# Scores of a cross-attention from a transposed, unnormalised copy of the context

**Trace summary.** How to read it: one execution, slowest core, us unless ns; L and a number is a source line. 1 busy time by engine, 2 the same in 40 slices (tenths; PEclk the granted TensorE clock), 3 DMA queues, 4 the chain that set the end, 5 groups by cost and what they waited for, 6 DMA issues and landing times.

```text
span 1594.3 us, 22904 instructions
## 1 busy us (share of the span) xinstructions
PE 1552.9 (97%) x7926; PEld 1264.1 (79%) x7926; DVE 1368.9 (86%) x2589; ACT 1147.5 (72%) x1482; POOL 701.4 (44%) x708
## 2 busy tenths in 40 slices
PE   7999999999999999999999999999999999999996
PEld 6877888887878878877888888878788787878875
DVE  6888988979889798897989989798897988978785
ACT  5676787777777777777767877777777767777663
POOL 4544533455433555434445334544345444344212
PEclk9999999999999999999999999999999999999998
DMA  3111110011110011110111000111100101100000
GB/s 127 58 38 35 38 35 16 25 37 38 35 40 16 21 38 35 39 35 2 38 37 38 35 24 17 37 38 35 39 27 11 38 35 40 35 3 16 17 1 4
DMA packets 21109, 50.72 MB, mean 32 GB/s; under 512 B 4185, under 2 KB 12674, under 8 KB 20610
## 3 DMA queue, kind: packets, MB, share of 16 engines
q1 hardware_dynamic: 20994, 49.25, 9.4%
HBM read 47.95 MB, written 1.17 MB: 31 GB/s over the span
## 4 chain that ended last, share of the span: by engine, by line
PE 75%; DVE 12%; ACT 8%; issue 5%; DMA 0%; POOL 0%; POOLq 0%; ACTq 0%; DVEq 0%
PE out_ps L1366 27%; PE score_ps L1366 27%; DVE p_lo L981 5%; PE bank_a L1561 4%; ACT p_hi L776 3%; PE bank_b L1442 2%; PE bank_a L1630 2%; PE bank_b L1550 2%; DVE q_lo L1032 1%; DVE expo L1236 1%; ACT L899 1%; ACT L839 1%; ACT q_hi L845 1%; DVE att_sum L1039 1%; PE bank_a L1569 1%
## 5 line engine op out<-in xcount | busy, mean ns | idle before, releaser
L899 ACT ACTIVATE expo<-score_ps 128x1024 f32<-128x1024 f32 (+1 forms) x416 | 427.9, 1029 | 261.7 <-PE score_ps L1366 258.8
L981 DVE TENSOR_TENSOR p_lo<-expo,p_hi 128x1024 fp32r<-128x1024 f32 (+1 forms) x416 | 547.9, 1317 | 16.9 <-ACT p_hi L776 16.1
L776 ACT CAST p_hi<-expo 128x1024 fp32r<-128x1024 f32 (+1 forms) x416 | 434.3, 1044 | 47.8 <-DVE expo L1236 35.7
L1236 DVE TENSOR_SCALAR expo<-expo 128x1024 f32<-128x1024 f32 (+1 forms) x416 | 332.9, 800 | 91.1 <-ACT expo L899 91.0
L289 POOL TENSOR_SCALAR ctx<-ctx,neg_mean,rstd 128x127 f32<-128x127 f32 (+1 forms) x416 | 330.5, 808 | 3.7
L1366 PE MATMUL score_ps<-q_hi,xt_hi 128*128 128x512 f32 x830 | 295.4, 437 | 0.0
L1366 PE MATMUL out_ps<-p_hi,xh_hi 128*128 128x512 f32 (+1 forms) x832 | 263.7, 398 | 14.2 <-DVE p_lo L981 9.8
L1366 PE MATMUL score_ps<-q_lo,xt_hi 128*128 128x512 f32 x830 | 259.4, 394 | 0.0
L1366 PE MATMUL out_ps<-p_lo,xh_hi 128*128 128x512 f32 (+1 forms) x832 | 258.1, 391 | 0.0
L1366 PE MATMUL score_ps<-q_hi,xt_lo 128*128 128x512 f32 x830 | 258.0, 392 | 0.0
L1366 PE MATMUL out_ps<-p_hi,xh_lo 128*128 128x512 f32 (+1 forms) x832 | 257.2, 390 | 0.0
(11 more groups left out here) (331 smaller groups left out, 1871.2 us busy)
## 6 DMA issues: line engine op xcount, KB each, us to landing
ctx<-in_ctx SPq DMA_DIRECT2D x32, 768.0 KB
shared<-recip_row SPq DMA_DIRECT2D x30, 512.0 KB, 3.6
kept_sb<-in_kept SPq DMA_DIRECT2D x1, 1412.0 KB, 5.9
shared<-in_project SPq DMA_DIRECT2D x1, 1090.0 KB, 5.1
ctx<-in_ctx SPq DMA_DIRECT2D x32, 32.5 KB
xq<-in_x SPq DMA_DIRECT2D x16, 64.0 KB, 4.4
kept_sb<-in_values SPq DMA_DIRECT2D x1, 1024.0 KB, 9.0
res<-in_x SPq DMA_DIRECT2D x16, 64.0 KB, 4.1
```

Source lines behind the costliest of these rows:

```text
L776: nc.scalar.copy(p_hi[i % P_BUFFERS][0:m, :], e_buffer(parity, i)[0:m, :]).then_inc(p_hi_ready, 1)
L899: nc.scalar.activation(e_buffer(it.parity, i)[0:m, :], score_ps[i % 2][0:m, :], ACT.Exp).then_inc(exp_ready, 1)
L981: nc.vector.tensor_tensor(p_lo[k][0:m, :], e_buffer(parity, i)[0:m, :], p_hi[k][0:m, :].bitcast(f32), ALU.subtract).then_inc(p_lo_ready, 1)
L1236: nc.vector.tensor_scalar(e, e, float(np.exp(-CLIP)), float(np.exp(CLIP)), ALU.max, ALU.min).then_inc(clipped, 1)
```

**Old kernel.**

- time, median of 3 runs (lowest to highest): 1594.57 us (1593.91 to 1597.84)
- profiled execution: time, span: 1596.07 us, 1594.3 us
- mean granted TensorE clock: 0.996
- busy: TensorE, VectorE, ScalarE, GpSimd: 97%, 86%, 72%, 44%
- DMA: 50.72 MB, mean 32 GB/s
- chain that ended last: TensorE 75%, VectorE 12%, ScalarE 8%, issue 5%

**Computes.**

```python
# 32 batches: x is (64, 128), ctx is (1601, 128); 16 heads of 64
lat = layernorm(layernorm(x));  c = layernorm(ctx)          # over the 128 features
q = lat @ Wq;  k, v = split(c @ Wkv)
attn = softmax(clip(q @ k.T / 8, -11, 11))
x = x + (attn @ v) @ Wo + bo
x = x + self_attention(layernorm(x))                        # causal, rotary, 16 heads on 4
x = x + experts(x)                                          # top 1 of 8
```

**Modification.** From the second pair on, the host's layout gives the context a second time, transposed (features on partitions, tokens along a partition in the order partition, tile), and its feature 0 once more as a row. The kernel loads features 1 to 127 into the former second context buffer, in two transfers of 112 and 15 partitions, broadcasts feature 0 over the same partitions, and GpSimd subtracts it in place. ScalarE and VectorE split the result, which they read with a stride of 13 elements, into xt_hi and xt_lo. Partition 0 of it holds each token's standard deviation, which GpSimd forms and a transfer brings there. The exponential multiplies the scores by the token's reciprocal deviation. The folded keys have their mean taken off once. All normalised contexts but that of batch 1 now share the first buffer, and statistics, normalising and rounding are moved to other steps. The value projection of the self-attention writes four products of 64 rows where it wrote two with the latents doubled.

```diff
-XT1_SLOTS = (3, 4, 5, 6)
-XT0_SLOTS = (14, 15, 16, 17)
+SUB1_SLOTS, SUB0_SLOTS = (6, 10, 12, 13), (17, 19, 21, 23)
+LOW1_SLOTS, LOW0_SLOTS = (8, 13, 14, 15), (19, 21, 23, 25)
...
-STATS0 = {0: (0, 3), 1: (3, 4), 4: (4, 8), 6: (8, 10), 7: (10, 13)}
-STATS1 = {12: (0, 2), 13: (2, 5), 14: (5, 8), 18: (8, 10), 19: (10, 13)}
-AGGR0, AGGR1 = 8, 20
-NORM0, NORM1 = (9, 10, 12, 13), (20, 21, 23, 24)
+STATS0, AGGR0, NORM0 = {8: (0, 5), 9: (5, 8), 10: (8, 13)}, 12, (12, 13, 14, 16)
+STATS1, STATS1_NEXT, AGGR1_NEXT, NORM1_NEXT = {23: (0, 3), 25: (3, 5)}, {0: (5, 13)}, 1, (1, 2, 3, 3)
...
+        xraw = ctx[1][:, :, :].rearrange("p t d -> p (t d)")
+        xraw_tiles = xraw.rearrange("p (n t) -> p t n", t=TILES)
+        def home(B):
+            return int(B == 1)
...
+        def load_raw(sp, B):
+            for on in (slice(16, 128), slice(1, 16)):
+                sp.dma_start(xraw[on, :], ctx_t[bass.ds(B, 1), on, :].rearrange("o d c -> d (o c)")).then_inc(xraw_in, 16)
...
+            sp.dma_start(xraw[0:1, :].rearrange("o (n t) -> o n t", t=TILES), std[:, :]).then_inc(xraw_in, 16)
...
+            for on in (slice(16, 128), slice(1, 16)):
+                sp.dma_start(x0[on, 0:cols.stop - cols.start],
+                             ctx_0[B, cols].partition_broadcast(on.stop - on.start)).then_inc(x0_in, 16)
...
+            nc.gpsimd.tensor_tensor(raw, raw, x0[:, 0:t * n].rearrange("p (t n) -> p t n", t=t), ALU.subtract).then_inc(sub_ready, 1)
...
+                    nc.scalar.copy(hi, raw).then_inc(xt_hi_ready, 1)
...
+                    nc.vector.tensor_tensor(lo, raw, hi.bitcast(f32), ALU.subtract).then_inc(xt_lo_ready, 1)
...
-                    if it.tiles and i == (8 if it.first else 3):
+                    if it.tiles and i == (8 if it.first else 5):
                         high_xh(2 * p + 1, 1)
...
-                            nc.scalar.activation(e_buffer(it.parity, i)[0:m, :], score_ps[i % 2][0:m, :], ACT.Exp).then_inc(exp_ready, 1)
+                            scale = rstd[(2 * p + b) % 4][0:m, t:t + 1] if p > 0 else 1.0
+                            nc.scalar.activation(e_buffer(it.parity, i)[0:m, :], score_ps[i % 2][0:m, :], ACT.Exp, scale=scale).then_inc(exp_ready, 1)
...
-                        if it.prep and i in XT0_SLOTS:
-                            k = XT0_SLOTS.index(i)
-                            transpose_context(it, f"xt0_{k}", 2 * n, 0, k)
...
                         for b in range(2):
-                            last = nc.tensor.matmul(bank_a[:, 256 * b:256 * b + 256], h_twice[:, b, :, :].rearrange("p two n -> p (two n)"), wv,
-                                                    start=True, stop=True)
+                            for half in range(2):
+                                on = slice(64 * half, 64 * half + 64)
+                                last = nc.tensor.matmul(bank_a[on, 128 * b:128 * b + 128], h_t[0][:, b * TOKENS:(b + 1) * TOKENS],
+                                                        of_heads[:, :, half, :], start=True, stop=True)
```

More of the change, by code:

```diff
@@ L66 @@
 B_BACK = [(1, "pt1"), (2, "pv1"), (10, "hot"), (12, "w2")]
[L67 to L71, removed]
-STATS0 = {0: (0, 3), 1: (3, 4), 4: (4, 8), 6: (8, 10), 7: (10, 13)}
-STATS1 = {12: (0, 2), 13: (2, 5), 14: (5, 8), 18: (8, 10), 19: (10, 13)}
-AGGR0, AGGR1 = 8, 20
-NORM0, NORM1 = (9, 10, 12, 13), (20, 21, 23, 24)
+A_PREP = [(slot, f"qp{r}") for r, slot in enumerate(QP_SLOTS) if r in QP_BANK_A]
+B_PREP = [(Z_SLOT, "zt")] + [(slot, f"qp{r}") for r, slot in enumerate(QP_SLOTS) if r not in QP_BANK_A]
+STATS0, AGGR0, NORM0 = {8: (0, 5), 9: (5, 8), 10: (8, 13)}, 12, (12, 13, 14, 16)
+STATS1, STATS1_NEXT, AGGR1_NEXT, NORM1_NEXT = {23: (0, 3), 25: (3, 5)}, {0: (5, 13)}, 1, (1, 2, 3, 3)
 A_FIRST = ([(3, "wv0"), (5, "n0"), (6, "n2"), (7, "b1")] + [(slot, f"xt1_{r}") for r, slot in enumerate((8, 9, 10, 11))])
@@ L113, in __init__ @@
         self.order_b, self.base_b = self.uses(B_FIRST, [(back, B_BACK, 2, PAIRS), (front, B_FRONT, 1, PAIRS),
-                                                        (tiles and not self.first, B_TILES, 1, PAIRS - 1), (prep, B_PREP, 0, PAIRS - 1)])
+                                                        (prep, B_PREP, 0, PAIRS - 1)])
     def uses(self, first, parts):
@@ L182, in perceiver_kernel @@
         var_eps = sb("var_eps", [128, TILES])
-        rstd = sb("rstd", [128, TILES])
+        rstd = [sb(f"rstd{i}", [128, TILES]) for i in range(4)]
+        std = sb("std", [128, TILES])
+        x0 = sb("x0", [128, 512])
         xq = sb("xq", [128, DIM])
-        zf = sb("zf", [128, DIM])
         zt = sb("zt", [128, PT])
@@ L223, in settle, with round_of, load_context @@
             engine.nop(nofuse=True)
-        def load_context(sp, b, n):
-            src = ctx_in[bass.ds(2 * n + b, 1), :, :]
+        xraw = ctx[1][:, :, :].rearrange("p t d -> p (t d)")
+        xraw_tiles = xraw.rearrange("p (n t) -> p t n", t=TILES)
+        def home(B):
+            return int(B == 1)
+        def round_of(r, *tensors):
+            tiles, n = tiles_of(r), 128 if r < ROUNDS - 1 else TAIL
+            return [x[:, tiles.start:tiles.stop, 0:n] for x in tensors]
+        def load_context(sp, B):
+            b = home(B)
+            src = ctx_in[bass.ds(B, 1), :, :]
             sp.dma_start(ctx[b][:, 0:FULL, :],
@@ L246, in latent_stats, with row_sums @@
             nc.vector.tensor_scalar(z_ve[:, :], z_mv[:, 1:2], 1.0 + EPS, EPS * EPS, ALU.mult, ALU.add).then_inc(z_stats_ready, 1)
-        def row_sums(dve, b, n, first, end):
+        def row_sums(dve, B, first, end):
+            b = home(B)
             if first == 0:
-                dve.wait_ge(ctx_loaded[b], 32 * n + 32)
+                dve.wait_ge(ctx_loaded[b], 32 * max(B, 1))
             for t in range(first, end):
@@ L619, in iteration @@
                                      x_pairs[bass.ds(r, 1), :, :].rearrange("o t d -> t (o d)")).then_inc(res_in, 16)
-                        reciprocals(2 * r + 1, 1)
-                    if it.prep:
-                        context_free(1, p)
-                        load_context(sp, 1, n)
+                        next_x0(B1, 0)
+                        sp.wait_ge(xt_lo_ready, ROUNDS * (B1 - 2))
+                        settle(sp)
+                        load_raw(sp, B1)
+                        load_deviations(sp, B1)
+                        sums_down(2 * r + 1, 1)
+                    if it.front:
+                        reciprocals(2 * r + 1)
+                        next_x0(B1, 1)
+                    if it.prep:
+                        context_free(B1 if it.front else 0)
+                        load_context(sp, B0)
+                    if it.first:
+                        sp.wait_ge(b_drained, it.b("n3"))
+                        settle(sp)
+                        sp.dma_start(kept_sb[:, :], kept).then_inc(kept_in, 16)
+                    if it.front:
+                        next_x0(B1, 2)
+                        next_x0(B1, 3)
                     if it.back:
@@ L627, in iteration @@
                         sp.dma_start(out_pairs[bass.ds(s, 1), :, :].rearrange("o t d -> t (o d)"), y_out[:, :]).then_inc(stored, 16)
-                    if it.tiles and p < LAST:
-                        reciprocals(2 * p, 0)
+                    if it.prep:
+                        next_x0(B0, 0)
+                        if it.first:
+                            context_free(1)
+                        else:
+                            sp.wait_ge(xt_lo_ready, ROUNDS * (B0 - 2))
+                            settle(sp)
+                        load_raw(sp, B0)
+                        load_deviations(sp, B0)
+                    if it.tiles and p < LAST:
+                        sums_down(2 * p, 0)
+                    if it.prep:
+                        next_x0(B0, 1)
+                    if it.tiles and p < LAST:
+                        reciprocals(2 * p)
+                    if it.prep:
+                        next_x0(B0, 2)
+                        context_free(B0)
+                        load_context(sp, B0 + 1)
+                        next_x0(B0, 3)
                 def tail():
@@ L681, in iteration @@
                             nc.gpsimd.tensor_tensor(odd, rope[2], rope[3], ALU.add).then_inc(rope_odd_ready, 1)
+                        if it.front and i in SUB1_SLOTS:
+                            subtract_x0(pool, 2 * p + 1, SUB1_SLOTS.index(i))
                         if it.prep and i in it.norm0:
-                            normalise(pool, 2 * n, 0, it.norm0.index(i))
+                            normalise(pool, 2 * n, it.norm0.index(i))
                         if it.tiles and p < LAST and i == 20:
                             divide_out(2 * p, 0)
-                        if it.prep and i in NORM1:
-                            normalise(pool, 2 * n + 1, 1, NORM1.index(i))
+                        if it.prep and i in SUB0_SLOTS:
+                            subtract_x0(pool, 2 * n, SUB0_SLOTS.index(i))
```

(64 more changed lines are left out.)

138 lines of the change are left out of this document (84 added, 54 removed).

**Predicted.** TensorE was taken to set the pace; 26 transposes of 0.11 us saved 2.9 us a pair, less about 1 us for local jams, so 15 x 1.9 = 28 us net, from 1594.6 to 1566 us, range 1546 to 1612 us.

**Outcome.** Run time went up by 13.7%.

The changed kernel takes 1813.34 us (median of 4 runs, 1810.52 to 1816.13) against 1594.24 us for the kernel before on the same chip: a ratio of 1.1365, 95% interval 1.1349 to 1.1382, 219.1 us slower. The profiled execution has a span of 1811.6 us and a mean granted TensorE clock of 0.965.

The account below looks back on a forecast made before the run.

Parts of the forecast that it names:

- The dropped transposes: On TensorE: 26 transposes of 0.11 us fewer in each of 15 pairs, 2.9 us a pair, 43 us in all.
- the 0.11 us: On TensorE: time of one transpose, from 0.44 us for a round taken as four context transposes.
- VectorE's added work: On VectorE: half of GpSimd's eight subtractions a pair each slow one operation by 0.8 us, 3.2 us a pair.
- Local jams should give back about 1 us: Across engines in each pair: jams take about 1 of the 2.9 us saved, leaving 15 x 1.9 = 28 us net.
- VectorE's average, 88.6 us: On VectorE: busy time a pair after the change, 85.4 us before plus 3.2 us; said to fit on average.
- TensorE's floor, 93.7 us: On TensorE: least time of a pair after the change, against 96.62 us before.
- the 2.9 us hoped for: On TensorE: saving a pair from 26 dropped transposes of 0.11 us, before local jams.
- The way to a slower end: Shared context buffer: ScalarE or VectorE waits 5 us a pair, adding 32 us, 1626 us; slower in all 0.26.
- The loads: On the load queues: nearly empty, so the loads were counted as nothing.

**Why the prediction was wrong.**

The forecast was 1566 us, faster by 28 us; the measured time is 1813.3 us, slower by 219 us, far outside the range of 1546 to 1612 us.

**Main cause, shown by leaving work out.** GpSimd became part of the path, in two ways. The first is its normalising. VectorE's statistics, GpSimd's power and normalising, ScalarE's and VectorE's rounding and the next load work on the one buffer of normalised contexts one after the other, twice a pair, and GpSimd's instructions run in order with the subtractions of feature 0 and the rotary products in the same queue. With the normalising left out from batch 2 on the time fell from 1813.3 to 1710.7 us, while VectorE's busy time did not fall (1515.0 to 1528.7 us): these 103 us were waiting, not VectorE's work. The second is its subtraction of feature 0, beside which operations of VectorE take longer. With the subtraction alone cut to one column the time fell by 63 us, to 1750.4 us, and VectorE's busy time by 85 us; with the normalising already left out, where GpSimd had 0% of the chain that ended last, the same cut gave 88 us and took 106 us off VectorE's busy time, to 1622.5 us. Together that is 191 of the 219 us. That it is the shared buffer that leaves the normalising so few steps is read from the program and not shown: no run gave a second buffer back, and only one other placement of the steps was tried.

**The dropped transposes: the count held, the gain could not be taken.** The step was that 26 transposes of 0.11 us leave each pair and give 43 us, as TensorE sets the pace. The row behind the 0.11 us was misread: the round between the two products at 784.84 and 786.66 us is one of four transposes of the attention weights (L1612). A round of the context (L1442) takes as long in the same chain of the kernel before, so the size stands:

```profile
786.22 0.44 PE bank_b L1612 x4
...
793.92 0.44 PE bank_b L1442 x4
```

TensorE did lose the context's rounds, but no longer sets the pace: its weight loads wait 163.9 us for p_lo where they waited 26.6 us. With normalising and subtraction both out of the way the kernel is still 28.7 us slower than before (1622.5 against 1593.9 us), so even then none of the 43 us showed. TensorE's busy time in that run, at the clock of before (0.997), was 27.0 us shorter than before (1525.9 against 1552.9 us).

**VectorE's added work: mis-sized.** The step was 4 x 0.8 = 3.2 us a pair from operations that meet one of GpSimd's eight subtractions of feature 0. Measured were 8.9 us (93.98 against 85.05 us), though a subtraction was as long as estimated (1.53 us on average against 1.5). Meetings were dearer and more: xh_lo, which I had not counted, rose from 1.88 to 3.05 us on average, the rotary product from 0.83 to 2.12 us. And the strided reads, which I had priced as the reads from PSUM were, cost by themselves: xt_lo took 1.08 us without a meeting (0.69 us before), ScalarE's xt_hi 1.12 us (0.59 us before).

**"Local jams should give back about 1 us": the step that failed.** I compared VectorE's average, 88.6 us, with TensorE's floor, 93.7 us, and took what fits on average as nearly free. Measured in its place: a pair lost 14.4 us and the 2.9 us hoped for, 17.3 us in all where 1 us had been allowed. The averages did not show the serial chain that crosses the engines: GpSimd was busy only 57.34 us of a pair's 111.02 and stood 24.9 us of it waiting for VectorE's statistics, and VectorE's share of the span fell from 86% to 84%.

**The way to a slower end was named, with a price too low.** It said that ScalarE or VectorE might stand in order for a late GpSimd by 5 us a pair, 1626 us, a time that the stated range, with its end at 1612 us, did not even hold. The trace has ScalarE standing 10.8 us a pair and VectorE 3.4 us at the rotary product. Nor are these waits a price: with ScalarE's wait removed by letting the rounding read other data, only 35 us came back (1777.9 us), since the rotary product, the next load and the subtraction stand behind the same chain and the normalising itself took longer (1026 against 853 ns an instruction); with the rounding moved two and three steps later, only 13 us (1800.1 us), since a late subtraction took its place, its load of feature 0 standing behind a context load that waits for the rounding.

**What held.** The loads count for little: DMA has 0% of the chain that ended last at twice the bytes (50.7 to 100.7 MB), although the loads of feature 0 kept GpSimd waiting 105.8 us in all. What the remaining 28.7 us and the lost 43 us are made of was not measured apart; the strided reads on VectorE and ScalarE and the scaled exponential are the candidates. With normalising and subtraction both out TensorE's weight loads still waited 96.9 us for p_lo, against 26.6 us before.

**What to carry to other kernels.**

Before moving work off the limiting engine, draw the chain that the new buffers impose, engine by engine, and compare its length with the steps between producer and consumer; a busy share of 44% doesn't say that an in-order engine is free to be waited for. Giving a buffer to a new tenant is part of the price: what was double-buffered becomes a serial loop (here read from the program, not tested by itself). And when a wait is removed and the time hardly moves, look for the next user of the same producer before dropping the theory: here removing ScalarE's wait gave 35 us back, and leaving out the producer's work 103 us.

**What the runs showed of the hardware.**

**VectorE and GpSimd stood for each other when both worked on SBUF tensors.** p_lo began at 978.52 us beside a subtraction that ended at 977.64 + 2.35 = 979.99 us, and ended at 981.07 us, 1.08 us after it: this fits its standing until then and running at its usual length of 1.21 us or a little less. GpSimd stands too: its two scalings of the head outputs took 5.13 us in this stretch and 2.98 us in another, and four instructions of its normalising took 4.37 us from 905.88 us on, beside p_lo and the clip, where nine took 4.01 us from 912.95 us on, beside only small operations of VectorE. Not every meeting costs VectorE: p_lo beside that normalising, at 906.00 us, kept 1.22 us. The clip, which reads one SBUF tensor, can be held as well: 1.70 us at 919.70 us beside the scalings, 0.68 us with nothing of GpSimd beside it. An operation that reads PSUM kept its length: in the kernel before, xt_lo took 0.68 us beside GpSimd's rotary product of 750.00 to 751.89 us, and 0.69 us on average.

```profile
750.37 0.68 DVE L1000 TENSOR_TENSOR xt_lo<-bank_a,xt_hi 128x512 fp32r<-128x512 f32 x1
```

The Trainium skill, "SBUF — State Buffer", section "Who interferes with whom", says that the two engines share a port pair as an exclusive lock, and that a VectorE instruction with two SBUF inputs contends with a GpSimd instruction that reads SBUF; the trace agrees for p_lo beside the subtraction (2.55 against 1.21 us). Had I counted by that rule, xh_lo and qk would have been in the sum.

**A stride of 13 elements costs on both engines.** ScalarE's copy of 128x512 took 1118 ns strided from SBUF, 591 ns from PSUM; VectorE's subtraction 1083 ns against 688 ns. The source changed too, but contiguous reads of SBUF don't cost this: xh_hi, 828 ns for 768 elements and 941 ns for 896, points to about 600 ns for 512 on ScalarE, and p_lo (1.21 us for 1024) and xh_lo (1.88 us for 1664) point to about 670 ns on VectorE (both estimates along a straight line).

**A scale for each partition costs the exponential 88 ns**: 1117 ns against 1029 ns. The Trainium skill, "ScalarE: Activation LUTs", section "What ACT_TABLE_LOAD costs", gives about 93 ns for each such operand; the trace agrees.

**TensorE's clock fell in some of the waits.** The mean granted clock was 0.965 (0.996 before). From 988 to 992 us TensorE was busy 1.83 us and the clock was 0.92; over the next 4 us, with TensorE busy throughout, it was 0.65, that is, in part at 1.2 GHz, and after that 1.00 again, at 2.4 GHz. Not every such stretch did this: from 876 to 880 us TensorE was busy 1.84 us, and the clock stayed at 1.00 there and over the next 4 us. The lower clock fits TensorE's being busy longer with fewer instructions; with normalising and subtraction both cut it was 0.997. What it cost of the 219 us was not measured apart.
